# A routed expert kernel: the rows of a slot stored in slot order and turned on VectorE in 32x32 blocks

### What does this kernel compute?

```python
# x: (4, 1024, 512); 8 experts, M = 256, top 2
gp = leaky(einsum('th,ehm->etm', x, w_gate))
up = einsum('th,ehm->etm', x, w_up)
y_all = einsum('etm,emh->eth', gp * up, w_down)
y = (y_all[topk_idx, tokens, :] * topk_w[..., None]).sum(routes)
y = y + (leaky(x @ sw_gate) * (x @ sw_up)) @ sw_down
z = einsum('bsd,eod->bseo', y, We) + be
out = x + einsum('bseo,bse->bso', z, top2_weights(y @ Wg.T))
```

### What does the change do?

The row gathers no longer depend on the routed stage's progress. As soon as the routing is known, GpSimd gathers slot after slot into a ring of two groups of two slots and stores each group to a DRAM buffer in slot order (`x_slots`). SyncE loads a slot from there in four DMAs, each with one quarter of the features (128) into 32 partitions, so that four 32x32 blocks beside one another per partition quarter hold the slot. VectorE's transpose turns all of them in one instruction into the PSUM bank that TensorE wrote before. Feature 4p + c comes to partition p in chunk c, so the gate and up weights are loaded in that order too (`"(p k) m -> p k m"`). TensorE's four turns per slot are gone. VectorE's order within a step changes: the second half of the down weights is subtracted one step later, behind the transpose. Two of four loads of down weights are issued only after 16 gathers and after the last gate and up split, and some raw weights lie elsewhere.

```diff
@@ -86,6 +86,9 @@
 
     xf = x.rearrange("b s d -> (b s) d")
     outf = out.rearrange("b s d -> (b s) d")
+    GROUP = 2
+    QUARTER = 32
+    x_slots = nc.dram_tensor("x_slots", (R_SLOTS[0] * P, D), F32).ap()
     cond_out = nc.dram_tensor("cond_slots", (R_SLOTS[0] * P, D), F32).ap()
     ffn_out = [nc.dram_tensor(f"ffn_slots{n}", (R_SLOTS[n] * P, D), F32).ap() for n in (1, 2)]
     p_rows = nc.dram_tensor("p_rows", (T // 2, D), F32).ap()
@@ -249,9 +252,13 @@
             raw_at(e, big_at + e * W_EXPERT + W_EXPERT // 2)
         raw_at(3, down_at + 3 * W_EXPERT // 2)
         until(shared_at)
-        for e in (4, 5, 6):
-            raw_at(e, shared_at + (e - EARLY) * W_EXPERT // 2)
+        raw_at(6, down_at + W_EXPERT)
+        for e in (4, 5):
+            raw_at(e, shared_at + (e - 3) * W_EXPERT // 2)
         until(work_at)
+        at(shared_at)
+        gather_ring = sb("gather_ring", [P, 2, GROUP, D], F32)
+        until(shared_at + W_EXPERT // 2)
         at(shared_at)
         bias = sb("bias", [P, E, D], F32)
         we_at = cursor[0]
...
@@ -581,7 +595,18 @@
             def load_raw(e):
                 for n, w in enumerate((w_gate, w_up)):
                     sp.dma_start(gu_raw[e][:, :, n * M:(n + 1) * M],
-                                 w[e].rearrange("(k p) m -> p k m", p=P)).then_inc(raw_loaded[e][0], 16)
+                                 w[e].rearrange("(p k) m -> p k m", k=KC)).then_inc(raw_loaded[e][0], 16)
+
+            def load_slot(s, u, first=False):
+
+                sp.wait_ge(x_stored[u // GROUP % 2], (s - u) * 4 + 16)
+                if not first:
+                    sp.wait_ge(turned[0], s - 1)
+                done, before = slot_loaded[u % 2]
+                src = x_slots[bass.ds(s * P, P), :].rearrange("(g i) (a f) -> a i g f", g=P // QUARTER, f=P)
+                for a in range(D // P):
+                    sp.dma_start(rows[a * QUARTER:(a + 1) * QUARTER, u % 2, :].rearrange("p (g f) -> p g f", f=P),
+                                 src[a]).then_inc(done, 16)
 
             sp.wait_ge(x_turned, NT)
             load_raw(3)
@@ -601,6 +626,8 @@
                 if b == 2:
                     sp.wait_ge(gu_hi, splits_before(2) + 1)
                     load_raw(6)
+                    for s in range(2):
+                        load_slot(s, s, first=True)
 
             def store_slots(n, dram, s, b):
                 sp.wait_ge(res_ready[n], s + 1)
@@ -609,10 +636,23 @@
             def cond_step(s, b):
                 store_slots(0, cond_out, s, b)
 
-            run(sp, cond_step, 0, 4, 2)
+            def slot_step(s, u):
+                load_slot(s + 5, (u + 5) % 4)
+                cond_step(s, u % 2)
+
+            for s in range(2, 5):
+                load_slot(s, s % 4)
+            for s in range(4):
+                slot_step(s, s)
             sp.wait_ge(gu_lo, GU_ALL)
-            load_shared(range(2))
-            run(sp, cond_step, 4, NS - 3, 2)
+            load_shared([1])
+            last = NS - 5
+            run(sp, slot_step, 4, last - last % 4, 4)
+            for s in range(last - last % 4, last):
+                slot_step(s, s % 4)
+            for s in range(last, NS - 3):
+                cond_step(s, s % 2)
+            load_shared([0])
 
             sp.wait_ge(turned[0], NS)
             for j in range(HALF, HALF + 2):
@@ -773,7 +813,7 @@
                                w_down[part].rearrange("e (k p) h -> p (e k) h", p=P)).then_inc(down_loaded, 16)
 
             pool.wait_ge(x_turned, NT)
-            for n in range(DOWN_LOADS - 1):
+            for n in range(2):
                 load_down(n)
 
             def gather_by(column, dst, src, done):
@@ -786,14 +826,6 @@
 
             def copy_slot_col(n, s, b):
                 nc.gpsimd.tensor_copy(slot_col[:, b:b + 1], idx[n][:, bass.ds(s, 1)]).then_inc(slot_col_copied[n], 1)
-
-            def gather_rows(s, b, first=False, last=False):
-                if not first:
-                    pool.wait_ge(turned[0], s - 1)
-                pool.wait_ge(slot_col_copied[0], s + 1)
-                if not last:
-                    copy_slot_col(0, s + 1, (b + 1) % 4)
-                gather_by(slot_col[:, b:b + 1], rows[:, b % 2, :], xf, gathered[0][b % 2])
 
             def gather_ffn(n, s, b, first=False, last=False):
 
@@ -847,13 +879,26 @@
 
 
             pool.wait_ge(routed[0], 1)
-            copy_slot_col(0, 0, 0)
-            for s in range(2):
-                gather_rows(s, s, first=True)
-            pool.wait_ge(gu_lo, splits_before(3) + 1)
-            load_down(DOWN_LOADS - 1)
-            run(pool, lambda s, b: gather_rows(s, b), 2, NS - 1, 4)
-            gather_rows(NS - 1, (NS - 1) % 4, last=True)
+            def store_ring(group):
+                first, last = group * GROUP, min((group + 1) * GROUP, NS)
+                pool.wait_ge(gathered[0][group % 2], 16 * GROUP * (group // 2) + 16 * (last - first))
+                pool.dma_start(x_slots[first * P:last * P, :].rearrange("(t p) d -> p t d", p=P),
+                               gather_ring[:, group % 2, 0:last - first, :]).then_inc(x_stored[group % 2], 16)
+
+            for s in range(NS):
+                group = s // GROUP
+                if s == DOWN_AFTER:
+                    pool.wait_ge(gu_lo, GU_ALL)
+                    for n in range(2, DOWN_LOADS):
+                        load_down(n)
+                if s % GROUP == 0:
+                    if group >= 2:
+                        pool.wait_ge(x_stored[group % 2], 16 * (group // 2))
+                gather_by(idx[0][:, s:s + 1], gather_ring[:, group % 2, s % GROUP, :], xf, gathered[0][group % 2])
+                if s % GROUP == GROUP - 1 and group:
+                    store_ring(group - 1)
+            for group in range((NS - 1) // GROUP - 1 + (NS % GROUP == 0), (NS - 1) // GROUP + 1):
+                store_ring(group)
 
 
             copy_token_cols(0, 0, 0, c_col_copied)
@@ -1088,13 +1133,6 @@
                     b_down(u - 1)
 
 
-            def turn_rows(s, b, first=False):
-                pe.wait_ge(gathered[0][b], turns(s, b))
-                if not first:
-                    pe.wait_ge(hi_done[0], s)
-                    pe.wait_ge(lo_done[0], s)
-                turn(ps_xT, rows[:, b, :]).then_inc(turned[0], 1)
-
             def gate_up(s, b, first=False):
                 e = expert_of(0, s)
                 pe.wait_ge(gu_lo, e + GU_AHEAD)
@@ -1130,17 +1168,14 @@
                 ins.then_inc(out_done[0], 1)
 
             def cond_step(s, b):
-                turn_rows(s + 1, 1 - b)
                 gate_up(s, b)
                 turn_hidden(s - 1)
                 down(s - 2, b)
 
 
+            b_down(UNITS - 1)
             pe.wait_ge(routed[0], 1)
-            turn_rows(0, 0, first=True)
-            b_down(UNITS - 1)
             for s in range(4):
-                turn_rows(s + 1, (s + 1) % 2)
                 gate_up(s, s % 2, first=s < 2)
                 if s == 1:
                     pe.wait_ge(s_p_copied, HALF)
@@ -1482,13 +1517,14 @@
 
             act.wait_ge(s_gu_done, 2 * UNITS)
             gu_high(3)
+            gu_high(5)
+            act.wait_ge(s_p_done, HALF - XB + 1)
             rows_hi(0, 0, first=True)
-            gu_high(5)
-            for j in range(HALF - XB, HALF - 2):
+            for j in range(HALF - XB, HALF - 1):
                 b_p_copy(j)
+            act.wait_ge(s_p_done, HALF)
             rows_hi(1, 1, first=True)
-            for j in range(HALF - 2, HALF):
-                b_p_copy(j)
+            b_p_copy(HALF - 1)
             gu_high(6)
             for s in range(4):
                 if s:
@@ -1876,6 +1912,16 @@
                 dve.wait_ge(hi_done[n], s + 1)
                 low(rows_T[:, pair(n, b), :, :, :], ps_rows[pair(n, b)] if n else ps_xT).then_inc(lo_done[n], 1)
 
+            def turn_rows(s, b, first=False):
+                done, before = slot_loaded[b]
+                dve.wait_ge(done, before + turns(s, b, each=16 * (D // P)))
+                if not first:
+                    dve.wait_ge(hi_done[0], s)
+                    dve.wait_ge(lo_done[0], s)
+                nc.vector.transpose(ps_xT.rearrange("p (c g i) -> p c g i", c=KC, g=P // QUARTER),
+                                    rows[:, b, :].rearrange("p (g j c) -> p c g j", g=P // QUARTER, c=KC)
+                                    ).then_inc(turned[0], 1)
+
             def hidden(s, b, first=False):
                 dve.wait_ge(leak_done, s + 1)
                 tt(leak[:, :], leak[:, :], ps_gu[b][:, 0:M], ALU.max).then_inc(max_done, 1)
@@ -1889,40 +1935,49 @@
                 tt(hid_T[:, 1, :, :].rearrange("p c n -> p (c n)"), ps_hT[:, 0:M],
                    hid_T[:, 0, :, :].rearrange("p c n -> p (c n)").bitcast(F32), ALU.subtract).then_inc(hidT_lo, 1)
 
-            def down_low(s):
-
-                e = dve.value_load(expert[0][0:1, bass.ds(s, 1)], min_val=0, max_val=E - 1)
```

(60 more changed lines are left out.)

### What does the profiler show before the change?

The page is one execution under the profiler, slowest core; times in us unless marked ns, Lnnn a source line. Parts: engine busy times, 40 slices in busy tenths (PEclk is TensorE's granted clock), DMA queues, the critical chain, the costliest instruction groups (busy, mean ns, idle before and its releaser), DMA issues.

```text
span 1104.4 us, 19808 instructions
## 1 busy us (share of the span) xinstructions
PE 1012.7 (92%) x5146; PEld 822.3 (74%) x5147; DVE 658.3 (60%) x1143; ACT 392.0 (35%) x731; POOL 324.6 (29%) x495
## 2 busy tenths in 40 slices
PE   7999999799999999999979999999899999999900
PEld 5778888677777777777758888888687887888700
DVE  5767654566666666666666554776565544666434
ACT  4412224455555555555552223332311111111100
POOL 0000010422222222222126531122333335777165
PEclk9999999899999999999999999999999999999955
DMA  8711241453333333333258774444744457899787
GB/s 308 277 64 39 77 146 64 134 181 104 106 103 102 106 103 106 99 110 99 91 192 278 273 254 147 134 131 120 245 164 146 150 163 253 296 327 316 258 290 246
DMA packets 98294, 187.85 MB, mean 170 GB/s; under 512 B 10104, under 2 KB 34680, under 8 KB 98120
## 3 DMA queue, kind: packets, MB, share of 16 engines
q1 hardware_dynamic: 72984, 106.75, 27.4%
q0 software_dynamic: 23248, 76.83, 24.9%
q10 hardware_dynamic: 2016, 3.67, 0.9%
HBM read 127.18 MB, written 60.03 MB: 170 GB/s over the span
## 4 chain that ended last, share of the span: by engine, by line
PE 82%; issue 6%; POOL 4%; DVE 3%; DMA 3%; ACT 1%; SPq 0%; POOLq 0%; DVEq 0%; ACTq 0%
PE ps_gu L1018 32%; PE ps_o L1018 22%; PE ps_o L1126 9%; PE ps_xT L936 5%; POOL last_z L781 3%; PE ps_hT L936 2%; PE ps_gu L936 2%; PE ps_yT L936 2%; PE ps_o L965 1%; PE ps_r L1168 1%; PE ps_o L1066 1%; PE ps_r L993 1%; PE ps_yT L1168 1%; PE ps_yT L1199 1%; DMA bias<-in_L_ffn_be 1%
## 5 line engine op out<-in xcount | busy, mean ns | idle before, releaser
L1018 PE MATMUL ps_o<-ffn_w,rows_T 128*128 x936 | 238.9, 404 | 3.8 <-DVE rows_T L1825 3.1
L1018 PE MATMUL ps_gu<-gu_w,rows_T 128*128 x852 | 218.8, 406 | 2.7 <-issue 0.5
L1018 PEld LDWEIGHTS ps_o<-ffn_w,rows_T 128*128 128x128 f32 x936 | 171.5, 190 | 40.9 <-issue 5.0
L1018 PEld LDWEIGHTS ps_gu<-gu_w,rows_T 128*128 128x128 f32 x852 | 156.9, 190 | 43.2 <-issue 10.8
L788 POOL COPY cols<-idx 128x1 uint32 (+1 forms) x149 | 31.3, 210 | 420.3 <-PE ps_xT L936 264.4
L1897 DVE TENSOR_TENSOR down_hl<-down_w,down_hl 128x512 fp32r<-128x512 f32 x142 | 98.2, 692 | 72.0 <-ACT down_hl L1343 72.0
L1126 PE MATMUL ps_o<-down_hl,hid_T 128*128 128x512 f32 x426 | 118.6, 413 | 3.6 <-DVE down_hl L1897 3.5
L1343 ACT ACTIVATE rows_T<-ps_xT 128x512 fp32r<-128x512 f32 x126 | 74.7, 593 | 110.0 <-PE ps_xT L936 110.0
L2018 DVE TENSOR_TENSOR res<-ps_o,bias 128x512 f32<-128x512 f32 x78 | 53.9, 691 | 90.4 <-PE ps_o L1018 78.3
L1018 PE MATMUL ps_gu<-sh_w,rows_T 128*128 128x512 f32 x384 | 98.7, 403 | 0.5 <-DVE s_hid L1841 0.5
L1343 ACT ACTIVATE down_hl<-down_w 128x512 fp32r x142 | 89.0, 627 | 27.4 <-issue 27.4
(11 more groups left out here) (191 smaller groups left out, 1381.5 us busy)
## 6 DMA issues: line engine op xcount, KB each, us to landing
ffn_slots<-res SPq DMA_DIRECT2D x78, 256.0 KB, 2.0
cond_slots<-res SPq DMA_DIRECT2D x71, 256.0 KB, 3.7
x_in<-in_x SPq DMA_DIRECT2D x8, 1024.0 KB, 7.2
we_raw<-in_L_ffn_We SPq DMA_DIRECT2D x32, 256.0 KB, 4.3
gu_raw<-in_L_cond_w_gate SPq DMA_DIRECT2D x8, 512.0 KB, 3.5
down_w<-in_L_cond_w_down POOLq DMA_DIRECT2D x4, 1024.0 KB, 9.4
gu_raw<-in_L_cond_w_up SPq DMA_DIRECT2D x8, 512.0 KB, 5.0
p_rows<-res SPq DMA_DIRECT2D x16, 256.0 KB, 2.1
```

The source lines that it names most:

```text
L1018: ins = pe.matmul(dst, lhs(l, c), rhs(r, c), start=n == 0, stop=n == len(steps) - 1)
```

### How fast was the old version?

| | before |
|---|---|
| time, median of 3 | 1108.05 us (1107.76 to 1109.91) |
| profiled execution: time, span | 1106.1 us, 1104.4 us |
| PE (TensorE matmul) busy | 1012.7 us, 92% |
| DVE (VectorE) busy | 658.3 us, 60% |
| ACT (ScalarE) busy | 392.0 us, 35% |
| POOL (GpSimd) busy | 324.6 us, 29% |
| mean DMA rate | 170 GB/s |
| granted TensorE clock, mean | 0.968 |
| share of the chain that ended last | PE 82%, issue 6%, POOL 4%, DVE 3%, DMA 3%, ACT 1% |

### What was expected?

The prediction took VectorE and TensorE together to bound the routed slots at 4.65 us each. From 1108 us it took off 25 for the slots and added 5 for the start: 1088, rounded to 1089 us, range 1070 to 1109.

### What happened to the run time?

Change in run time: +3.3%.

| | before | after |
|---|---|---|
| time, median | 1108.19 us (1107.76 to 1109.91) | 1144.47 us (1138.05 to 1147.51) |
| ratio | | 1.0332, 95% interval 1.0306 to 1.0358: slower |
| profiled execution: time, span | 1106.1, 1104.4 us | 1143.46, 1141.7 us |
| PE busy | 1012.7 us, 92% | 999.3 us, 88% |
| DVE busy | 658.3 us, 60% | 730.4 us, 64% |

Where the 37.3 us between the two spans lie can be read from the starts of five groups of matmuls on TensorE's timeline: the first down product, the fourth and the last gate and up product of the routed stage (67 slots apart), the first product of the shared expert behind it, and the end.

A forecast was written before the change was run, and what follows sets the result against it.

The forecast's parts named there:

- a gain of 25 us: Routed stage: a slot period of 4.65 us instead of 5.0, so 0.35 us saved in each of 71 slots.
- TensorE's turns: Four turns taken out of each routed slot on TensorE: 0.36 us saved as they overlap neighbours, 0.6 at their full time.
- The price of the transpose: VectorE's turning of a slot's rows: one 128x512 pass from SBUF to PSUM, estimated at 0.68 us like a subtraction.
- The slot from sums of busy time: Routed slot: VectorE's 3.9 us and TensorE's 4.4 to 4.6 us together were to set a period of 4.65 us.
- The traffic beside the products: Routed slots: 256 KB written and read again per slot was to run beside the products, off the path.
- The start: Before the first down product: down weights loaded behind sixteen gathers move it from 211.94 to near 217, about 5 us lost.
- The other side named in the prediction: VectorE's transpose takes 1.3 us, its slot exceeds 5.0 us, kernel near 1118 us; all slower outcomes had chance 0.13.

### Why was the prediction wrong?

The forecast was a gain of 19 us, to 1089, in a range of 1070 to 1109; its own sum gave 1088. The kernel took 1144.47 us, 36 us more than before. The largest part of the error is the slots of the routed stage: a gain of 25 us was forecast for them, and they took 21 us more. The profiled spans differ by 37.3 us: 21.0 in the 67 slots between the fourth and the last, 11.3 at the start of the routed stage, 3.3 at its end, 1.7 elsewhere. In the slots, putting TensorE's turns and VectorE's old order back took 12.2 us off, leaving out the gathers and stores beside the slots took 8.9 us off, and both together 20.1: VectorE's turn, where it stands among the other operations, and the new traffic are the cause there. These are single executions, and stretches with gathers differ by some 3.5 us without such a cause. The start was tested by a run too; the end of the stage rests on the trace alone.

**The price of the transpose: mis-sized.** It was taken as 0.68 us, the time of a subtraction over the same 512 columns. It took 1.11 us; over 256 columns 0.65. That is 1.8 ns a column, where VectorE's subtraction takes 1.05 (0.42 us for 256 columns, 0.69 for 512): a slope 1.7 times as steep. It is a transpose of float32 that reads words four apart and writes PSUM; which of these makes it slow was not separated. The Trainium skill, "Vector Engine (DVE) Microarchitecture Reference", section "The reshape front-end and per-opcode configuration", says of the transpose that it is "Pipelined to sustain one element per cycle per lane". The trace does not bear that out for this form, at 1.8 ns a column.

**The slot from sums of busy time: the step that failed most.** The prediction set the slot by adding up busy time: VectorE's work, 3.9 us a slot, against TensorE's 4.4 to 4.6, which it put at 4.65 us for the two together. It became 5.34, where the kernel before had 5.03. VectorE was never full: it was busy 32.12 of 40 us where the slot took 5.2. What set the slot was a chain over two slots: a down product's end, a register load and the high part of the down weights on ScalarE, the low part on VectorE, the transpose, the rows' split, the hidden rows, and the gate and up product that needs the bank they free. The transpose stood in it with 0.95 us, in front of three operations that TensorE waited for. With the same transpose moved to where VectorE waited for ScalarE anyway, the 67 slots took 14.8 us less and the kernel 1131.8 us; without gathers a slot then took 4.93 us, less than before the change. With the transpose halved, a pair of slots without gathers got shorter by just the 0.46 us saved in one. TensorE's turns, which it replaced, were read as 0.36 to 0.60 us a slot on TensorE. That was nearly right: a slot in which TensorE waits for nothing takes 4.54 us after and 4.86 before. But in every second slot the freed time turned into waits: TensorE was busy 39.71 of 40 us before and 35 to 37 after.

**The traffic beside the products: called off the path, and it was not.** The prediction put the added DMA traffic at nothing, as running beside the products. The rows move three times (gathered, stored, loaded), at 229 GB/s in all instead of 104. No product waited for such a transfer in the stage, so far the prediction was right. But the register loads that pick a slot's expert got slow at times: up to 1.34 us on ScalarE, never above 0.29 us before or with the gathers and stores left out. ScalarE's load stands in the chain. There the waits for it came to 0.22 us more a slot, as much as the difference between slots with gathers beside them (5.44 us) and without (5.21). VectorE's register loads, two a slot, became as slow at times, up to 1.43 us. With gathers and stores left out the 67 slots took 8.9 us less. That the traffic lengthens the slots is shown by that run and by the two stretches of one execution. That it goes by the register loads rests on these numbers agreeing, no run having changed the loads alone, and how much of it is ScalarE's and how much VectorE's is open.

**The start: right in kind, half in size.** A loss of 5 us was forecast, since half the down weights is loaded behind sixteen gathers. It was 10.1 us to the first down product: from the fifth gather on a pair and its store took 8 us and not 6 to 7, the loads were issued at 208.22 and not 204, and their data came at about 219.5 and not 215. TensorE waited 15.43 us and then ran slowly for a while: its granted clock was 0.50 from 222 to 225 us, the lower of its two levels (1.2 of 2.4 GHz), and 0.74 on average from 180 to 226 us, 0.93 before. (The kernel before had such a stretch too, behind its wait of 6.50 us for a gather: 0.54 from 203 to 208 us.) Its first down product took 3.21 us instead of 1.64, and the way to the next product 1.2 us more. With two gathers fewer ahead of the loads the first down product came 5.7 us earlier. That kernel took 1138.4 us, which the intervals do not clearly tell apart from 1144.5.

**The end of the stage: not seen.** The load of shared gate weights was moved behind the last slots and now goes out 0.5 us ahead of the first rows of the next stage; TensorE waits 3.90 us for those rows, 0.85 before. The stretch is 3.3 us longer. No run put that load back, so this cause is read from the trace and not shown.

**The other side named in the prediction** was near in its mechanism: a transpose of 1.3 us would lift VectorE's slot with its waits above 5.0 us, and the kernel would take 1118 us. All slower outcomes together had a chance of 0.13. It needed less than 1.3 us: at 1.11 us, placed in the chain, the slot without traffic was already 5.2 us. The traffic and the end of the stage were in neither account.

### What carries over to other kernels?

When work moves from a full engine to one with slack, do not compare sums of busy time: follow the chain of waits over as many steps as it takes to come back to the same operation, and see behind which wait the moved operation will stand. Put it where its engine idles already. And when a change reorders loads so that something can start early, list what now starts late: here the late down weights cost more than the early rows gave.

### What did the runs show of the hardware that was not expected?

- VectorE's 32x32 transpose of float32, reading words four apart in SBUF and writing PSUM, took 1.11 us for 128x512 and 0.65 us for 128x256.
- Register loads from SBUF, 0.28 us on ScalarE's sequencer and 0.30 on VectorE's and TensorE's, took up to 1.34, 1.43 and 0.86 us at times while gathers and stores brought the DMA rate to some 225 to 230 GB/s. With TensorE's turns back they did as well (up to 1.22 us on ScalarE), without gathers and stores they did not (0.29), with 100 GB/s.
- TensorE's four turns of a 128x512 tile in front of a product took 0.36 us up to the product's start, though each single one shows 0.27 us.
